# One FP4 quantizer pass for the x rows and the gated rows of neighbouring token tiles, with the softmax shift split on VectorE, in an attention and FFN kernel

## The diff under test

x and gated rows get one tensor, `wide`, of 128 + 352 columns. In a round, one quantizer runs over x of tile i and the gated rows of tile i-1 together, in nine passes of 480 columns instead of twice nine. Its last pass (the store) comes after the first row maximum of the next round, and the transpose of x's quantized rows moves from TensorE's step 0 to its step 1. The softmax shift is negated and split into a high and a low part on VectorE before the transpose, on a 128x8 tile; TensorE transposes both parts at once and ScalarE only copies them, where before ScalarE made the high part and VectorE the low part behind it. `move_context` moves one interval back, and `attention_out` and the transposes of the context shift by up to one step. In the tail, gate and up of tile i-1 come ahead of the quantizer that now also covers x of tile i, and the tail has nine iterations and one addition behind them. The groups of `whole_values` stay tiles 0 to 3 and 4 to 7.

```diff
     NRING = 6
-    GROUP = 4
     NSPLIT = 6
...
     F_TILES = {2: (0, 1), 4: (1, 3), 6: (3, 5), 7: (5, 6)}
+    P_TILES = {5: (0, 4)}
+    P_TILES_NEXT = {1: (4, 8)}
+    WIDE = D + I
     FW = 2 * DC
...
         row_max = sb("row_max", [P, 2, NT])
-        shift_hi = sb("shift_hi", [NT, P], F32R)
-        shift_lo = sb("shift_lo", [NT, P], F32R)
+        shift_split = sb("shift_split", [P, 2, NT], F32R)
+        shift_rows = sb("shift_rows", [2 * NT, P], F32R)
         prob = sb("prob", [P, 2 * NRING, HALF])
...
         rstd2 = sb("rstd2", [P, 1])
-        x2n = sb("x2n", [P, D])
-        xq = sb("xq", [P, D])
+        wide = sb("wide", [P, WIDE])
+        wide_q = sb("wide_q", [P, WIDE])
+        x2n, hidden = wide[:, 0:D], wide[:, D:]
+        xq, hq = wide_q[:, 0:D], wide_q[:, D:]
         xq_t = sb("xq_t", [P, P])
...
         gated = sb("gated", [P, I])
-        hidden = sb("hidden", [P, I])
-        hq = sb("hq", [P, I])
         hq_t = sb("hq_t", [P, NIK * P])
         y = sb("y", [P, 2, D])
-        quant_x = [sb(f"quant_x{i}", [P, n]) for i, n in enumerate((D // FP4_BLOCK,) * 3 + (D,))] + [sb("quant_x4", [P, D], BF16)]
-        quant_h = [sb(f"quant_h{i}", [P, n]) for i, n in enumerate((NB_H,) * 3 + (I,))] + [sb("quant_h4", [P, I], BF16)]
+        quant = [sb(f"quant{i}", [P, n]) for i, n in enumerate((WIDE // FP4_BLOCK,) * 3 + (WIDE,))] + [sb("quant4", [P, WIDE], BF16)]
...
-            def shift_high(n):
+            def copy_shift(n):
                 act.wait_ge(max_transposed, n + 1)
-                nc.scalar.mul(shift_hi[:, :], miscA[0:NT, 0:P], -1.0).then_inc(shift_ready, 1)
+                nc.scalar.copy(shift_rows[:, :], miscA[0:2 * NT, 0:P]).then_inc(shift_ready, 1)
...
-            def shift_low(n):
-                dve.wait_ge(shift_ready, 2 * n + 1)
-                nc.vector.scalar_tensor_tensor(out=shift_lo[:, :], in0=miscA[0:NT, 0:P], scalar=-1.0, in1=shift_hi[:, :],
-                                               op0=ALU.mult, op1=ALU.subtract).then_inc(shift_ready, 1)
+            def split_maxima(n, h):
+                dve.wait_ge(probe_reduced, NT * (n + 1))
+                high, low = shift_split[:, 0, :], shift_split[:, 1, :]
+                nc.vector.tensor_scalar(high, row_max[:, h % 2, :], -1.0, None, ALU.mult).then_inc(maxima_ready, 1)
+                dve.wait_ge(maxima_ready, 2 * n + 1)
+                nc.vector.scalar_tensor_tensor(out=low, in0=row_max[:, h % 2, :], scalar=-1.0, in1=high.bitcast(F32),
+                                               op0=ALU.mult, op1=ALU.subtract).then_inc(maxima_ready, 1)
...
                 dve.wait_ge(gated_ready, i + 1)
-                nc.vector.scalar_tensor_tensor(out=hidden[:, :], in0=gated[:, :], scalar=0.5, in1=up_ps[:, 0:I],
+                nc.vector.scalar_tensor_tensor(out=hidden, in0=gated[:, :], scalar=0.5, in1=up_ps[:, 0:I],
                                                op0=ALU.mult, op1=ALU.mult).then_inc(hidden_ready, 1)
-            def largest_hidden(i):
-                chain_h2.begin(dve, i)
-                dve.wait_ge(hidden_ready, i + 1)
-                hquant.largest()
+            def largest(i, q):
+                chain_q.begin(dve, i)
+                if q is not quantize_hidden:
+                    dve.wait_ge(x2n_ready, i + 1)
+                if q is not quantize_x:
+                    dve.wait_ge(hidden_ready, i)
+                q.largest()
+            def store_quantized(i, q):
+                chain_q.resume(dve, i, 8)
+                q.store().then_inc(quantized, 1)
+                chain_q.end()
...
-            xquant = Quantizer(chain_x, quant_x, x2n[:, :], xq[:, :])
-            hquant = Quantizer(chain_h2, quant_h, hidden[:, :], hq[:, :])
+            quantize_both = Quantizer(chain_q, quant, wide[:, :], wide_q[:, :])
+            quantize_x = Quantizer(chain_q, quant, x2n, xq)
+            quantize_hidden = Quantizer(chain_q, quant, hidden, hq)
...
                 if t == 2 * NIK:
-                    return Quantizer(chain_s, quant_h, wdown_raw[:, :], wq_down[:, :])
+                    return Quantizer(chain_s, quant, wdown_raw[:, :], wq_down[:, :])
                 rows = IK[t % NIK][1]
-                return Quantizer(chain_s, quant_h, wraw[0:rows, t, :], wq_x[0:rows, t, :])
+                return Quantizer(chain_s, quant, wraw[0:rows, t, :], wq_x[0:rows, t, :])
...
                         minus_mean_scaled(b + 1)
+                    q = quantize_both if s2 else quantize_x
                     reduce_probe(0)
-                    if s3:
-                        chain_h2.resume(dve, i - 2, 4)
-                        hquant.exponents()
-                        hquant.steps()
+                    if s2:
+                        store_quantized(i - 1, quantize_both if s3 else quantize_x)
                     if low[0]:
...
                         wquant.largest()
-                    if s3:
-                        hquant.add()
                     reduce_probe(2)
-                    if before:
-                        move_context(n - 1)
                     if s1:
...
                     reduce_probe(3)
+                    if before:
+                        move_context(n - 1)
                     if s1:
                         aggregate2()
-                    if s3:
-                        hquant.subtract()
+                    if not (last and h + 1 >= H):
+                        split_maxima(n + 1, h + 1)
                     if s1:
...
                         wquant.invert()
-                    if s3:
-                        hquant.store().then_inc(hq_ready, 1)
-                        chain_h2.end()
                     reduce_probe(4)
...
                     reduce_probe(5)
-                    if not (last and h + 1 >= H):
-                        shift_low(n + 1)
                     if s1:
                         normalize_x2(h, i)
-                    if s2:
-                        largest_hidden(i - 1)
-                    if s1:
-                        xquant.largest()
-                        xquant.scales()
-                        xquant.invert()
-                    if s2:
-                        hquant.scales()
+                        largest(i, q)
+                        q.scales()
+                        q.invert()
                     if weights:
...
                         wquant.steps()
-                    if s1:
-                        xquant.divide()
-                        xquant.exponents()
-                        xquant.steps()
                     if not last:
...
                     if s1:
-                        xquant.add()
+                        q.divide()
+                        q.exponents()
+                        q.steps()
                     if weights:
...
                     if s1:
-                        xquant.subtract()
-                        xquant.store().then_inc(xq_ready, 1)
-                        chain_x.end()
+                        q.add()
+                        q.subtract()
                     if weights:
                         wquant.subtract()
-                    if s2:
-                        hquant.invert()
-                        hquant.divide()
                     if weights:
...
             variance2((B - 1) * NT)
-            for k in range(NT + 2):
+            for k in range(NT + 1):
                 i = (B - 1) * NT + k
-                s1, s2, following = k < NT, k < NT + 1, k + 1 < NT
+                s1, following = k < NT, k + 1 < NT
+                q = quantize_both if s1 else quantize_hidden
                 if s1:
                     normalize_x2(k, i)
-                chain_h2.resume(dve, i - 2, 4)
-                if s1:
-                    xquant.largest()
-                hquant.exponents()
-                if s1:
-                    xquant.scales()
-                hquant.steps()
-                if s1:
-                    xquant.invert()
-                hquant.add()
-                if s1:
-                    xquant.divide()
-                hquant.subtract()
-                if s1:
-                    xquant.exponents()
-                hquant.store().then_inc(hq_ready, 1)
-                chain_h2.end()
-                if s1:
-                    xquant.steps()
-                if s2:
-                    gate(i - 1, TAIL[3])
-                if s1:
-                    xquant.add()
+                gate(i - 1, TAIL[3])
+                up(i - 1, TAIL[4])
+                largest(i, q)
                 if following:
                     front(k + 1)
-                if s2:
-                    up(i - 1, TAIL[4])
-                if s1:
-                    if following:
-                        chain_v.wait()
-                    xquant.subtract()
+                q.scales()
                 if following:
+                    chain_v.wait()
                     aggregate2()
-                if s2:
-                    largest_hidden(i - 1)
```

(109 more changed lines are left out.)

6 lines of the change are left out of this document (2 added, 4 removed).

## What the kernel has to compute

```python
def fp4_quant_dequant(x):            # blocks of 16 along the last axis
    xb = x.reshape(shape[:-1] + (shape[-1] // 16, 16))
    scale = jnp.maximum(jnp.max(jnp.abs(xb), -1, keepdims=True) / 6.0, 1e-12)
    idx = jnp.searchsorted(_MID, jnp.abs(xb / scale))
    return (_GRID[idx] * jnp.sign(xb) * scale).reshape(shape)
def fp4_linear(x, w): return einsum('bsk,nk->bsn', fp4_quant_dequant(x), fp4_quant_dequant(w))

x = x + attention(layernorm(x))      # q, k, v from latents; softmax(q k^T * scale) v; W_O
n = layernorm(x)
h = silu(fp4_linear(n, w_gate)) * fp4_linear(n, w_up)        # 352 columns
out = x + fp4_linear(h, w_down)
```

## The kernel as it stood

| | |
|---|---|
| time, median of 3 runs (lowest to highest) | 1508.89 us (1508.43 to 1511.58) |
| profiled execution: own time, span | 1508.97 us, 1507.2 us |
| busy: TensorE (PE), VectorE (DVE), ScalarE (ACT), GpSimd (POOL) | 86%, 80%, 68%, 69% |
| chain that ended last, by engine | DVE 45%, PE 33%, issue 11%, ACT 7% |

### Profiler output for the unedited kernel

How to read it: one execution, slowest core, us unless ns; L and a number is a source line. 1 busy time by engine, 2 the same in 40 slices (tenths; PEclk the granted TensorE clock), 3 DMA queues, 4 the chain that set the end, 5 groups by cost and what they waited for, 6 DMA issues and landing times.

```text
span 1507.2 us, 34396 instructions
## 1 busy us (share of the span) xinstructions
PE 1296.3 (86%) x11297; PEld 910.4 (60%) x11297; DVE 1202.5 (80%) x3475; ACT 1032.2 (68%) x2147; POOL 1038.9 (69%) x1695
## 2 busy tenths in 40 slices
PE   6588998889889888989888988989889898888875
PEld 4355565666566665656666665666656665666543
DVE  3265666889888888888888887988898888888787
ACT  3267777877678776877677766877768777777521
POOL 3067777767777777777778677777777677788810
PEclk7679999999999999999999999999999999999966
DMA  2210011101100111101111011101110011100000
GB/s 72 66 39 23 14 49 37 29 16 57 46 27 27 28 50 32 32 23 57 41 28 30 20 47 42 34 23 48 41 31 23 5 57 46 34 9 9 11 16 13
DMA packets 58665, 50.23 MB, mean 33 GB/s; under 512 B 15621, under 2 KB 43078, under 8 KB 58488
## 3 DMA queue, kind: packets, MB, share of 16 engines
q1 hardware_dynamic: 58488, 48.03, 11.3%
HBM read 10.04 MB, written 4.19 MB: 9 GB/s over the span
## 4 chain that ended last, share of the span: by engine, by line
DVE 45%; PE 33%; issue 11%; ACT 7%; POOL 2%; SPq 1%; DVEq 0%; DMA 0%; ACTq 0%; POOLq 0%
DVE pair_max L864 12%; PE values_ps L1324 6%; PE scores_ps L1296 6%; PE rowmax_ps L1280 4%; ACT above L622 4%; PE values_ps L1310 2%; PE values_ps L1312 2%; DVE quant_x L320 2%; DVE quant_x L326 2%; DVE hidden L936 2%; DVE xq L345 2%; DVE gated L930 2%; DVE quant_h L341 2%; DVE context L881 2%; DVE quant_h L308 2%
## 5 line engine op out<-in xcount | busy, mean ns | idle before, releaser
L564 POOL TENSOR_TENSOR prob_lo<-prob 128x256 f16<-128x256 f32 x1024 | 627.9, 633 | 379.7 <-ACT above L622 371.9
L672 ACT ACTIVATE prob<-scores_ps 128x512 f32<-128x512 f32 x1024 | 607.9, 601 | 168.2 <-PE scores_ps L1296 167.6
L864 DVE CUSTOM_DVE_ANT_0 pair_max<-rowmax_ps,above 128x512 f32<-128x512 f32 x512 | 351.9, 687 | 157.5 <-ACT above L622 139.2
L1296 PE MATMUL scores_ps<-cq,kk 100*128 100x512 f32 x1024 | 414.2, 471 | 30.6 <-ACT prob L672 27.2
L566 POOL TENSOR_TENSOR prob_lo<-prob 128x256 f16<-128x256 f32 x512 | 341.6, 667 | 4.5 <-ACT prob L672 4.5
L622 ACT ACTIVATE above<-rowmax_ps 128x512 f32<-128x512 f32 x512 | 304.6, 595 | 39.3 <-PE rowmax_ps L1280 38.9
L1280 PE MATMUL rowmax_ps<-kk,cq 98*128 98x512 f32 x512 | 219.2, 428 | 31.4 <-DVE row_max L864 31.1
L1310 PE MATMUL values_ps<-cval,prob 128*128 128x65 f16 x3072 | 235.5, 195 | 6.2 <-POOL prob_lo L566 4.9
L1310 PEld LDWEIGHTS values_ps<-cval,prob 128*128 128x128 bf16 x3072 | 212.9, 101 | 36.0 <-issue 18.5
L1312 PE MATMUL values_ps<-cval,prob_lo 128*128 128x65 f16 x3072 | 234.1, 195 | 0.0
L1296 PEld LDWEIGHTS scores_ps<-cq,kk 100*128 100x128 f32 x1024 | 176.8, 195 | 90.7 <-ACT prob L672 65.3
(11 more groups left out here) (215 smaller groups left out, 2019.4 us busy)
## 6 DMA issues: line engine op xcount, KB each, us to landing
kk<-stage_hi SPq DMA_DIRECT2D x128, 66.0 KB
kk<-stage_hi SPq DMA_DIRECT2D x128, 64.0 KB
kk<-stage_lo SPq DMA_DIRECT2D x128, 64.0 KB
kk_diff<-stage_hi SPq DMA_DIRECT2D x64, 66.0 KB
x_in<-in_L_attn_h_t_dram SPq DMA_DIRECT2D x8, 512.0 KB, 4.5
x_res<-in_L_attn_h_t_dram SPq DMA_DIRECT2D x64, 64.0 KB, 1.9
out_dram<-y SPq DMA_DIRECT2D x64, 64.0 KB
cq<-cq SPq DMA_DIRECT2D x8, 392.0 KB
```

The source lines that it names most:

```text
L564: pool.tensor_tensor(prob_lo[:, r, part], prob[:, r, part], prob_hi[:, r, part], ALU.subtract)
L672: nc.scalar.activation(prob[:, u % 2 * NRING + tile % NRING, :], scores_ps[u % 2][:, :], ACT.Exp).then_inc(prob_ready, 1)
L864: nc.vector.tensor_tensor_reduce(out=pair_max[:, :], in0=rowmax_ps[1][:, :], in1=above[:, j % 2, :], scale=1.0, scalar=LOWEST, op0=ALU.add ...
L1296: mm(to[:, :], kk[h][:, t * P:(t + 1) * P], cq[par][h % 2][:, cols(half)], start=True, stop=True)\
```

## Timing with the edit

Change in run time: +1.4%.

The changed kernel takes 1532.43 us (median of 4 runs, 1529.10 to 1534.71), the kernel before 1510.24 us in the same comparison: ratio 1.0141, 95% interval 1.0111 to 1.0172. It is slower, where faster was forecast. The profiled execution has a span of 1527.2 us.

A forecast was written before the change was run, and what follows sets the result against it. It took TensorE and VectorE as both near their limit in the rounds, TensorE's idle time of about 2.5 us a round capping the gain. 45 us less in rounds and 10 more in the tail gave 1474 us, range 1448 to 1505.

The forecast's parts named there:

- 45 us less in the rounds: Rounds: 0.8 us a round expected to reach the time, over the 56 rounds that carry a tile.
- 10 us more in the tail: Tail: about 1.5 us a step more over nine steps, less the step that is gone.
- The step that failed in the tail: Tail: gate and up now stand between x's store and the next quantizer, about 10 us more.
- both its terms: Tail: 3.3 us from x's store to tanh's end, mostly idle for VectorE; merged passes give back some 1.5 us.
- The step that failed in the rounds: Rounds: VectorE relieved of about 3 us a round, of which 0.8 us a round reaches the time.
- VectorE's relief: Rounds: nine merged passes save 2.5 to 3 us; with the shift's wait gone, about 3 us a round.
- a wait for ScalarE that goes: Rounds: the low shift's 0.86 us wait a round vanishes; two operations of about 0.2 us replace the shift.
- the merged passes save most of a pass's fixed part: Rounds: 480 columns take about 0.87 us, 0.4 us less than two passes; a 0.22 us pass saved almost whole.
- The case named as the strongest way to slower: Rounds and tail: TensorE's pace leaves near zero gain, tail costs 10 us: 1520 us; chance of slower overall 0.13.

## Review

### Why the prediction was wrong

The forecast was 1474 us, 45 us less in the rounds and 10 us more in the tail; measured are 1532.4 us, 22 us more than before. Of the 58 us between forecast and measurement some 40 lie in the rounds and some 18 in the tail.

**The main cause of the loss is the order in the tail.** With one quantizer for x of a tile and the gated rows of the tile before, gate and up must come ahead of the quantizer, and they need x of the tile before to be transposed, multiplied and put through tanh. Behind the rounds nothing else is left for VectorE in that time: it stood idle 4.15 us in six of nine steps, such a step took 11.16 us instead of 6.96, and the tail 100.7 us instead of 72.9. With two interleaved quantizers in the tail alone, and all else of the change kept, the kernel took 1502.0 us instead of 1532.4.

**The step that failed in the tail: the size of both its terms.** The prediction saw this chain and took it at 3.3 us, from the store of x to the end of tanh, with 1.5 us given back by the merged passes: about 1.5 us more a step over nine steps, less the step that is gone, 10 us in all (the sum is loose: nine times 1.5 less a step of 6.96 gives 6.5). It measured 27.8 us. First, the 3.3 us were read from a step in which the gate product took 0.76 us, at TensorE's higher clock; the next step of the same trace had 1.38 us there and 4.66 us in all, which VectorE's other work hid. With the chain open it came out at 5.03 us, 4.15 of them idle. Second, the 1.5 us are a saving in durations, which was 1.2 us a step; but before, passes of two tiles alternated and overlapped, so that from start to start the eighteen took 4.62 us and the nine merged ones, each waiting for the one ahead, 4.42. Gate and up, now without other work between them, took the 0.2 us back. Together 4.2 us more a step instead of 1.5. What a TensorE at the higher clock would have saved of it was not tried; by the two steps before, an estimated 1.4 us a step.

**The step that failed in the rounds: from relieved work to time.** The prediction took VectorE's relief for about 3 us a round, from fewer passes and from a wait for ScalarE that goes, and 0.8 us a round, 45 us over 56 rounds, for what of it would reach the time. Measured are 1.1 us less work a round and 0.1 us less time, 5.3 us over 55 rounds; and that goes with TensorE's granted clock, 1.00 instead of 0.98, not with the relief, for eight rounds with the full clock in both kernels took 172.3 us after the change and 170.1 before. Of the relief, the merge itself gave 2.3 us in durations, near the estimate, and 1.9 with overlap counted once; 0.75 us went to small operations that ran longer (0.70 us instead of 0.34 for the normalization of x, 0.53 and 0.14 us instead of 0.28 for the softmax shift). The larger mistake is the second half. TensorE does not wait for VectorE's load, it waits at a few places for one result each, and the change left such a place as it was (the value products, which wait 0.59 us a round for the normalization of the context, `normalize_whole`), moved the wait with the instruction (the transpose of x, 0.57 us at step 0 before, 0.43 us at step 1 after), or made one longer: the products for the next heads' row maxima waited 0.80 us a round for VectorE instead of 0.47, since merged passes of 0.95 us now stand ahead of two of the row maxima. The first two were tested; the third is read from the trace alone. VectorE's time won turned into its own wait for ScalarE ahead of the row maxima, 184.5 us instead of 81.9, 48 us of which it had before spent waiting for ScalarE at the shift. (The prediction also gave a round 23.4 us; it was 21.3, and its sum does not use this.)

**This was tested from both sides.** With VectorE's work unchanged and only the normalization of the context put ahead of gate and up, the 55 rounds took 29 us less and the kernel 1502.3 us. With the transpose of x put behind the value products it took 1521.0 us. With 28 us of useless work added to VectorE where it had time, it took 1540.5 us, 8 more: the load counts, but for about a third of its size.

**What was right:** that the merged passes save most of a pass's fixed part in the rounds. The addition over 480 columns took 0.82 us there against 0.53 and 0.75. The Trainium skill says, in "VectorE: DVE Perf Modes", section "The TRN2 errata — SBUF-src ops pay a fixed extra latency per instruction", that this latency is paid once an instruction, so that one large operation pays it once. The trace agrees in durations; in the tail, where independent passes alternated, little of it was left to save. The case named as the strongest way to slower, no gain in the rounds and 10 us more in the tail, came true in kind, with too small a cost for the tail. Its reason, that TensorE's own pace holds the rounds, did not: 29 us were to be had there with every engine's work unchanged.

### What to carry to other kernels

Before crediting relief of an engine, list the places where the limiting engine waits for it, each with the instruction that ends the wait, and ask of each whether the change makes that one result earlier, and what longer instruction now stands ahead of it. Merging two independent chains ties their inputs together: inside a full pipeline that is hidden, but in the drain behind it the sum of both latencies lies open, so walk the drain's chain in each engine's new order, and at the clock of an engine that now idles. Price a merge from start to start and not by durations, where the passes already overlap. Compare stretches at the same granted clock before crediting a change with their difference.

### What was not expected of the hardware

Operations of VectorE over 8 or 128 columns took 0.53 and 0.70 us in the rounds of the changed kernel, and the same normalization 0.34 us in its tail, where GpSimd does almost nothing. The start and end times in the traces separate this further. Of the 55 normalizations in the rounds before, 41 ran while GpSimd had no instruction running, and took 0.33 us; in the changed kernel all 55 ran beside GpSimd at work, and took 0.70 us on average. The merged division took 0.66 us in the 12 rounds where GpSimd was idle meanwhile and 1.03 us in the 36 where it was busy throughout. Gate, which reads one operand from PSUM, the memory that TensorE writes, took 0.52 us beside GpSimd in the rounds and 0.52 in the tail. On the other side, the larger group of GpSimd's 128x256 passes went from 636 to 680 ns in the same change, the smaller from 672 to 660:

```profile
L567 POOL TENSOR_TENSOR prob_lo<-prob 128x256 f16<-128x256 f32 x879 | 580.1, 680 | 248.2 <-ACT above L625 241.8 <-ACT prob L675 0.4 <-issue 0.3
```

That the two engines hold each other up fits these numbers, but no run here took GpSimd's work away, so it is not shown; nor is how they do it.

The short stretches at the lower clock cost the rounds of the kernel before some 14 us, and whole runs differ likewise. Of its 15 runs beside the experiments, the fastest, 1499.53 us, had a granted clock of 0.951 over its span, and one of 1515.96 us had 0.939 (though the slowest, 1516.80 us, had 0.948).
